# Layer 0 of a two-layer block: value tiles ahead of the score steps, query rotations ahead of the second-half norms, maxima units in pairs, the value bias on POOL

## The chip, the cores and the metric

The kernel runs on the 8 cores of one Trainium2 chip, as one launch. Every core computes layer 0 in full and its own eighth of layer 1. The time is device microseconds of the slowest core; three runs of the kernel before gave 416.82, 417.44 and 423.25 us, median 417.44.

## The reference

Two layers over x of 1024 tokens by 256. Only the attention of layer 0 is touched:

```
xn = layernorm(x)                                   # 1024 x 256
Q, K, V = xn W^T + b       (16 heads of 16)         # then rope on Q and K (pairs of columns turned by cos, sin)
s = softmax(causal(Q K^T / 4)) V                    # per head, over all 1024 tokens
x = x + (s Wo^T + bo) * silu(ffn0(xn))              # layer 0; layer 1 follows in the same form
```

## The kernel before

`attention0` writes a list of work by hand for each engine; semaphores order them. Tokens come in two halves of 512 (c = 0, 1), heads in groups of four.

**Number format.** Products in full precision are made of three passes: each operand is split into a high part (a cast) and a low part (operand minus high part), and `three_pass` adds hi*hi, hi*lo and lo*hi.

**Jobs of PE.** Each takes the next of seven PSUM banks in the order of `ring_jobs`, and waits until the job seven places earlier has been read out (`bank_free`):
- B0 to B4 turn the rope tables, X0 to X3 turn the normed tokens (two token tiles each; X2 and X3 are the second half, and need its norms, `normed(4..7)`, on DVE).
- J0 to J15 project: J(2u) and J(2u+1) are the columns of query or key set u, plain and with swapped pairs. On DVE `rope(j)` multiplies each with its table (L707); their sum is the rotated set. Sets 0 and 1 (keys and queries, first half, heads 0 to 7) are added on DVE (L712), sets 2 to 7 on POOL (L603). ACT makes the high part (`rotated_hi`, L485), DVE (sets 0 and 1, L717) or POOL (L609) the low part.
- Z(u) spreads set u over four banks, two heads per row block; it waits for all four banks first. ACT copies them to kz or qz (L492), DVE a part of sets 0 and 1 (L722).
- V0 to V7 are the value tiles: six matmuls of 256 columns and two more that add the bias through an identity (L349, L350). ACT copies each to vz (L501).
- S(n), 160 units: blocks of scores whose row maxima DVE reduces (L772). R(n): the scores once more, transposed, with the maxima taken off; ACT exponentiates (L559). The units of a group of four heads alternate between the rows 0 to 63 and 64 to 127 of the array. `negated` on POOL splits the maxima of a phase (12 or 28 units), and m(p) turns them.

**Order.** First the jobs of `BEFORE`, then steps: step n issues S(n) and, from step 39 on (`LAG`), R(n - 39), with J, Z, V and m at the steps that `J_STEP`, `Z_STEP`, `V_STEP` and `M_STEP` say, and `weighted` (probabilities times values) from step 45. So S stands alone in the steps 0 to 38; from step 39 on a unit of either parity stands beside one of the other. The other engines run through the same steps in the same order. POOL has a list of its own: `root(0)`, `root(1)`, mask casts, low parts of the value weights and bias, `weights_lo(1)`, then `rotated(2)`, `rotated(3)`, `negated(0)` and so on.

SP issues all loads at the start; layer 0's are complete before step 0. The later stages (feed-forward, layer 1) begin when `attention0` has ended.

Of the kernel before, what the change touches and what calls it, by code (L numbers as in the profile page):

```python
# [86 lines left out]
def attention0(nc, w, x0, xn_tok, xn_hi, xn_lo, ident, zero, qz, kz, vz, wv, diag_ident, diag_mask, diag_mask_t, att):  # L87
# [59 lines left out]

    ring_jobs = list(BEFORE)
    for step in range(STEPS):
        ring_jobs += [("S", step)] if step < ALL else []  # L150
        ring_jobs += [("R", step - LAG)] if 0 <= step - LAG < ALL else []
        ring_jobs += [("m", p) for p in range(NP) if M_STEP[p] == step]
        ring_jobs += [("J", j) for j in J_STEP if J_STEP[j] == step]
        ring_jobs += [job for u in Z_STEP if Z_STEP[u] == step for job in Z(u)]
        ring_jobs += [("V", t) for t in V_STEP if V_STEP[t] == step]
        ring_jobs += [("T", p) for p in range(NP) if T_STEP[p] == step]
    ring_index = {job: r for r, job in enumerate(ring_jobs)}

    with Scope(nc) as s:
# [88 lines left out]
        with nc.Block() as block:  # L248
# [24 lines left out]
            def _(pe):  # L273
# [65 lines left out]
                def values(t):  # L339

                    bank = bank_free(("V", t))
                    if t == 0:

                        pe.wait_ge(wv_lo_done, 2)
                        pe.wait_ge(v_hi_done, 3)
                    out = bank[:, 0:D]
                    three_pass(pe, out, [(xn_hi[:, k, tok(t)], xn_lo[:, k, tok(t)], wv["wv_hi"][:, k, :], wv["wv_lo"][:, k, :])
                                         for k in range(NK)], stop=False)
                    pe.matmul(out, wv["ident_r"][:, :], wv["bv_hi"][:, :], start=False, stop=False)  # L349
                    pe.matmul(out, wv["ident_r"][:, :], wv["bv_lo"][:, :], start=False, stop=True).then_inc(v_ready, 1)  # L350
# [88 lines left out]
                for kind, n in BEFORE:  # L439
                    if kind != "Z":  # L440
                        {"B": table_transposed, "X": norm_transposed, "J": project}[kind](n)
                    elif n % TP == 0:
                        spread(n // TP)
                for step in range(STEPS):
                    for _ in zip_longest(pieces(step) if step < ALL else (), scores(step - LAG) if 0 <= step - LAG < ALL else ()):
                        pass
                    for p in range(NP):
                        if M_STEP[p] == step:
                            maxima_transposed(p)
                    for j in J_STEP:  # L450
                        if J_STEP[j] == step:
                            project(j)
# [13 lines left out]
            def _(act):  # L466
# [111 lines left out]
            def _(pool):  # L578
# [22 lines left out]
                def rotated(u):  # L601
                    pool.wait_ge(terms_done, 2 * u + 2)
                    pool.tensor_tensor(rot[:, u % 2, :], terms[:, u % 2, 0, :], terms[:, u % 2, 1, :], ALU.add)\  # L603
                        .then_inc(rot_done, 1)
                    pool.wait_ge(r_hi_done, u + 1)
                    if u >= 2:
# [3 lines left out]
                        .then_inc(r_lo_done, 1)  # L610

# [19 lines left out]
                root(1)  # L631
# [3 lines left out]
                pool.wait_ge(v_hi_done, 2)  # L635
# [11 lines left out]
                pool.wait_ge(v_hi_done, 4)  # L647
# [7 lines left out]
            def _(dve):  # L655
# [39 lines left out]
                def rope(j):  # L695
# [66 lines left out]
                norm_lo(3)  # L762
# [3 lines left out]
                for step in range(STEPS):  # L766
                    if step < ALL:
# [6 lines left out]
                                          ALU.max).then_inc(max_done, 1)  # L774
                    for j in J_STEP:
# [847 lines left out]
def build(nc, a):  # L1623
    with Scope(nc) as s:
# [22 lines left out]
        with Scope(nc) as s0:  # L1647
# [206 lines left out]
```

## Time and profile before

The profiled execution took 416.2 us; the profile is of its slowest core, core 0.

| core | span us | mean granted clock | step 0 starts | step 39 starts |
|---|---|---|---|---|
| 0 | 414.6 | 0.942 | 33.4 | 93.1 |
| 1 | 406.2 | 0.957 | 32.5 | 86.7 |
| 2 | 408.4 | 0.962 | 34.9 | 89.4 |
| 3 | 410.0 | 0.950 | 32.5 | 88.1 |
| 4 | 405.5 | 0.962 | 32.4 | 86.9 |
| 5 | 410.2 | 0.963 | 33.9 | 88.2 |
| 6 | 409.0 | 0.961 | 33.5 | 92.2 |
| 7 | 406.5 | 0.962 | 33.4 | 88.0 |

On core 0 PE is busy for 367.0 us (89%), DVE 233.1, ACT 192.8, POOL 69.0. A granted clock of 1.00 is TensorE at 2.4 GHz, 0.50 at 1.2 GHz. The step columns are the first starts of the matmuls of L367 (maxima units) and L389 (scores).

### The profile page before, as it was taken

The numbers are of one execution on the slowest core, as the hardware profiler recorded it, in microseconds if no ns is written. First come the engines' busy times: TensorE is split into PE (matmuls) and PEld (weight loads), VectorE is DVE, ScalarE is ACT, GpSimd is POOL, SyncE is SP. The second block draws the span as 40 slices with busy tenths as digits, with TensorE's granted clock in tenths as the row PEclk, the third lists the DMA queues.
The fourth block names the chain that finished last, engine by engine and source line by source line (L and its number), as shares of the span: only waits on it lengthen the run. The fifth ranks groups of instructions, "written<-read, shape, count | busy, mean of one in ns | idle before, by whom it ended". The sixth has DMA issues, their size and how long they took to land. (4 is left out here: it accounts for less than half of the span.)

```text
span 414.6 us, 8055 instructions; the slowest of 8 cores (405.5 to 414.6 us)
## 1 busy us (share of the span) xinstructions
PE 367.0 (89%) x2480; PEld 254.0 (61%) x2480; DVE 233.1 (56%) x471; ACT 192.8 (46%) x389; POOL 69.0 (17%) x105
## 2 busy tenths in 40 slices
PE   0868999979999999997868789999699999799996
PEld 0745766647546365462538678888588557356765
DVE  4575464667877878771014674557835432576540
ACT  3433035456666766767744333424133522454430
POOL 5303242421000000000000540203323113000000
PEclk9975599979999999999995999999979999999999
DMA  6600000000000000000007997000000000500000
GB/s 157 171 0 2 0 2 2 3 0 2 4 2 3 4 2 4 2 3 4 0 2 238 324 337 299 0 2 1 2 1 2 2 0 2 202 2 0 1 2 13
DMA packets 7297, 18.63 MB, mean 45 GB/s; under 512 B 1236, under 2 KB 4952, under 8 KB 6488
## 3 DMA queue, kind: packets, MB, share of 16 engines
q1 hardware_dynamic: 7104, 18.04, 13.7%
q8 instruction: 22, 0.36, 0.4%
q14 instruction: 19, 0.16, 0.1%
q10 hardware_dynamic: 152, 0.07, 0.1%
HBM read 17.85 MB, written 0.13 MB: 43 GB/s over the span
## 5 line engine op out<-in xcount | busy, mean ns | idle before, releaser
L772 DVE TENSOR_REDUCE a_part<-a_ring 128x4 f32<-128x512 f32 (+1 forms) x160 | 93.2, 632 | 45.6 <-PE a_ring L375 34.4
L559 ACT ACTIVATE a_prob<-a_ring 128x512 f32<-128x512 f32 (+1 forms) x160 | 80.5, 556 | 37.1 <-PE a_ring L397 24.8
L367 PE MATMUL a_ring<-kz,qz 64*128 64x512 f32 (+3 forms) x192 | 65.6, 431 | 2.0 <-DVE qz L722 1.8
L389 PE MATMUL a_ring<-qz,kz 64*128 64x512 f32 (+3 forms) x192 | 62.5, 417 | 1.5 <-DVE a_part L772 1.4
L367 PEld LDWEIGHTS a_ring<-kz,qz 64*128 64x128 f32 x192 | 33.3, 196 | 32.0 <-issue 30.4
L418 PE MATMUL a_O<-a_prob,vz 128*32 128x512 f32 (+3 forms) x384 | 39.3, 495 | 4.1 <-ACT a_prob L559 4.0
L389 PEld LDWEIGHTS a_ring<-qz,kz 64*128 64x128 f32 x192 | 31.5, 186 | 13.4 <-issue 12.8
L372 PE MATMUL a_ring<-diag_mask,diag_ident 64*128 64x128 bf16 x128 | 28.2, 236 | 0.0
L397 PE MATMUL a_ring<-diag_mask_t,diag_ident 64*128 64x128 bf16 x128 | 25.8, 218 | 0.0
L1600 DVE TENSOR_REDUCE a_neg_max<-a_S 128x1 f32<-128x256 f32 (+3 forms) x16 | 13.2, 823 | 19.5 <-PE a_S L1502 19.5
L394 PE MATMUL a_ring<-diag_mask_t,diag_ident 64*128 64x64 bf16 x128 | 24.1, 201 | 0.0
L375 PE MATMUL a_ring<-diag_mask,diag_ident 64*128 64x64 bf16 x128 | 23.5, 195 | 0.0
L1500 PE MATMUL a_S<-kT,qT 128*128 128x512 f32 (+1 forms) x48 | 20.1, 528 | 3.7 <-ACT a_prob L1575 2.7
L1575 ACT ACTIVATE a_prob<-a_S,a_neg_max 128x256 f32<-128x256 f32 (+3 forms) x16 | 12.7, 794 | 22.1 <-DVE a_neg_max L1600 22.1
L1210 POOL TENSOR_TENSOR b_rot<-b_t 128x512 f32<-128x512 f32 x12 | 15.3, 1276 | 37.1 <-DVE b_t L1324 35.1
L1534 PE MATMUL a_O<-a_pT,first 128*128 128x512 f32 (+3 forms) x64 | 20.0, 436 | 0.7 <-DVE a_pT L1615 0.7
L81 PE MATMUL m_bank<-xn_hi,f_w_hi 128*128 128x512 f32 x48 | 18.8, 392 | 0.0
L81 PE MATMUL m_bank<-xn_lo,f_w_hi 128*128 128x512 f32 x48 | 18.8, 392 | 0.0
L81 PE MATMUL m_bank<-xn_hi,wf_lo 128*128 128x512 f32 x48 | 18.7, 389 | 0.0
L794 DVE RECIPROCAL a_rinv<-a_ring 128x16 f32<-128x16 f32 x8 | 2.1, 258 | 28.1 <-PE a_ring L435 27.9
L625 POOL CAST a_neg_parts<-a_neg 128x8 fp32r<-128x8 f32 x16 | 2.6, 193 | 91.0 <-DVE a_neg L785 91.0
L81 PE MATMUL a_ring<-xn_hi,w_hi 128*128 128x512 f32 x32 | 16.3, 509 | 1.3 <-DVE xn_lo L692 1.3
(216 smaller groups left out, 809.7 us busy)
## 6 DMA issues: line engine op xcount, KB each, us to landing
wf<-in_wf SPq DMA_DIRECT2D x6, 384.0 KB, 6.7
wq<-in_wq SPq DMA_DIRECT2D x1, 2048.0 KB, 27.2
a_wo<-in_wo SPq DMA_DIRECT2D x1, 2048.0 KB, 8.0
wd<-in_wd SPq DMA_DIRECT2D x1, 1792.0 KB, 25.6
wg<-in_wg SPq DMA_DIRECT2D x1, 1760.0 KB, 16.0
wu<-in_wu SPq DMA_DIRECT2D x1, 1760.0 KB, 21.2
first<-in_x_tok SPq DMA_DIRECT2D x4, 256.0 KB, 6.1
x_tok<-in_wkv SPq DMA_DIRECT2D x1, 1024.0 KB, 11.4
```

The lines of the kernel that those rows point to most:

```text
L81: last = pe.matmul(out, a, b, start=start and n == 0, stop=stop and n == 3 * len(terms) - 1, skip_group_check=not check)
L367: last = pe.matmul(bank[:, at:at + w_], qz[rows, i // QBLOCKS, pair, i % QBLOCKS * P:i % QBLOCKS * P + P], kz[rows, pair, k:k + w_], start ...
L372: pe.matmul(bank[:, at - P:at], diag_ident[rows, 0, :], diag_mask[rows, 0, :], start=False, stop=False)
L375: last = pe.matmul(bank[:, at - P // 2:at], diag_ident[rows, 1, :], diag_mask[rows, 1, P // 2:P], start=False, stop=True)
L389: last = pe.matmul(bank[:, at:at + w_], kz[rows, pair, j * P:j * P + P], qz[rows, q // HALF, pair, q % HALF:q % HALF + w_], start=True, st ...
L394: pe.matmul(bank[:, at:at + P // 2], diag_ident[rows, 0, :], diag_mask_t[rows, 0, 0:P // 2], start=False, stop=False)
L397: last = pe.matmul(bank[:, at:at + P], diag_ident[rows, 1, :], diag_mask_t[rows, 1, :], start=False, stop=True)
L418: last = pe.matmul(O[32 * hh:32 * hh + 32, q - c * HALF:q - c * HALF + w_], vz[:, j, HG * g + hh, :], prob[:, quad % RING, hh, at:at + w_] ...
L559: act.activation(prob[:, n // HG % RING, hh, 0:w_], bank_of(("R", n))[:, 0:w_], ACT.Exp, scale=SCALE0)\
L772: dve.tensor_reduce(part[:, c, g % 2, by_side(hh), slot:slot + w_ // P], bank_of(("S", step))[:, 0:w_].rearrange("p (b x) -> p b x", x=P), ...
L1500: pe.matmul(S[u % 2][:, at:to], qT[:, g, a, :, :].rearrange("p h i -> p (h i)"), kT[:, g, at:to], start=True, stop=to != n)
L1534: last = pe.matmul(O[:, a * P:QB * P], v[:, j, g * DH1:g * DH1 + DH1], pT[g % 2][:, j, a:QB, :].rearrange("p a c -> p (a c)"), start=j == ...
```

## The change

All of it is in `attention0` and the tiles that `build` hands to it.

1. V0 and V1 go behind J3, V2 and V3 behind Z0; B3, B4, X2 and X3 go into the steps 1 and 3, and with them `normed(4..7)`, `norm_lo(2..3)`, ACT's table copies, `norm_hi(2..3)` and `weights_hi(1)`. On DVE the ropes of sets 0 and 1 and their low parts stand ahead of the small norm steps.
2. J, Z and V4 to V7 get other steps.
3. The steps below 38 issue two maxima units every second step, their matmuls interleaved (`together`).
4. The value bias is no longer added by PE: POOL adds it to vz in place (`biased`). The casts of bias and identity, the bias's low part and the tiles for them go.
5. The sum of a rotated set is made on DVE for all sets; POOL keeps the low parts of sets 2 to 7. ACT's `rotated_hi(u)` comes two steps after J, not four.

```diff
-    BEFORE = [("B", 0), ("B", 1), ("X", 0), ("X", 1), ("B", 2)] + [("J", j) for j in range(4)] + Z(0) + \
-             [("B", 3), ("B", 4), ("X", 2), ("X", 3)] + Z(1)
-    J_STEP = {2 * u + n: 5 * u - 9 + n for u in range(2, NU) for n in range(2)}
-    Z_STEP = {u: J_STEP[2 * u + 1] + 8 for u in range(2, NU)}
-    V_STEP = {t: 5 * t + 3 for t in range(NT)}
+    BEFORE = [("B", 0), ("B", 1), ("X", 0), ("X", 1), ("B", 2)] + [("J", j) for j in range(4)] + [("V", 0), ("V", 1)] + Z(0) + \
+             [("V", 2), ("V", 3)] + Z(1)
+    B_STEP = {3: 1, 4: 1}
+    X_STEP = {2: 3, 3: 3}
+    J_STEP = {2 * u + n: 4 * u - 2 + n for u in range(2, NU) for n in range(2)}
+    Z_STEP = {u: J_STEP[2 * u + 1] + 9 for u in range(2, NU)}
+    V_STEP = {t: 8 * (t - TH) + 9 for t in range(TH, NT)}
...
+    def together(step):
+
+        if step < LAG - 1:
+            return () if step % 2 else (step, step + 1)
+        return (step,) if step < ALL else ()
+
...
@@ PE
-                                         for k in range(NK)], stop=False)
-                    pe.matmul(out, wv["ident_r"][:, :], wv["bv_hi"][:, :], start=False, stop=False)
-                    pe.matmul(out, wv["ident_r"][:, :], wv["bv_lo"][:, :], start=False, stop=True).then_inc(v_ready, 1)
+                                         for k in range(NK)]).then_inc(v_ready, 1)
...
-                        pe.wait_ge(v_out, NT)
-                        pe.wait_ge(vz_set, 1)
+                        pe.wait_ge(vz_set, 1 + NT)
...
-                    for _ in zip_longest(pieces(step) if step < ALL else (), scores(step - LAG) if 0 <= step - LAG < ALL else ()):
+                    for _ in zip_longest(*(pieces(n) for n in together(step)), scores(step - LAG) if 0 <= step - LAG < ALL else ()):
...
@@ ACT
-                act.activation(wv["bv_hi"][:, :], w["bv"][:, :], ACT.Copy).then_inc(v_hi_done, 1)
-                act.activation(wv["ident_r"][:, :], ident[:, :], ACT.Copy).then_inc(v_hi_done, 1)
                 rotated_hi(0)
+                value_out(0)
+                value_out(1)
                 rotated_hi(1)
                 operands_out(0)
-                table_out(3)
-                table_out(4)
-                norm_hi(2)
-                norm_hi(3)
+                value_out(2)
                 operands_out(1)
-                act.wait_ge(*w["w1_loaded"])
-                weights_hi(1)
+                value_out(3)
...
@@ POOL
                 def rotated(u):
-                    pool.wait_ge(terms_done, 2 * u + 2)
-                    pool.tensor_tensor(rot[:, u % 2, :], terms[:, u % 2, 0, :], terms[:, u % 2, 1, :], ALU.add)\
-                        .then_inc(rot_done, 1)
                     pool.wait_ge(r_hi_done, u + 1)
...
+                def biased(t):
+                    pool.wait_ge(v_out, t + 1)
+                    pool.tensor_tensor(vz[:, t, :, 0:DH0], vz[:, t, :, 0:DH0], w["bv"][:, :].rearrange("p (h d) -> p h d", h=H0), ALU.add)\
+                        .then_inc(vz_set, 1)
...
-                pool.tensor_tensor(wv["bv_lo"][:, :], w["bv"][:, :], f32(wv["bv_hi"][:, :]), ALU.subtract).then_inc(wv_lo_done, 1)
+                root(1)
+                for t in range(TH):
+                    biased(t)
                 weights_lo(1)
                 rotated(2)
+                biased(4)
                 rotated(3)
                 negated(0)
                 rotated(4)
+                biased(5)
                 rotated(5)
                 negated(1)
                 rotated(6)
+                biased(6)
                 rotated(7)
+                biased(7)
...
@@ DVE
-                    if u < 2 and swapped:
+                    if swapped:
...
                 rope(0)
                 rope(1)
+                rope(2)
                 rotated_lo(0)
+                rope(3)
                 for n in range(2, 6):
                     small(1, n)
-                for t in range(TH, NT):
-                    normed(t)
-                rope(2)
-                rope(3)
+                rotated_lo(1)
                 operand_out(0, 1)
-                rotated_lo(1)
                 operand_out(0, 3)
-                norm_lo(2)
-                norm_lo(3)
...
+                    if step < 2:
+                        normed(TH + 2 * step)
+                        normed(TH + 2 * step + 1)
+                    for b in X_STEP:
+                        if X_STEP[b] + 1 == step:
+                            norm_lo(b)
```

## Rows read from the trace of the kernel before

**Rows 1.** List of cores: span and mean granted clock.
```profile
core 0: 414.6 us, clock 0.942
...
core 5: 410.2 us, clock 0.963
```

**Rows 2.** Score line, cores 0, 1, 5; maxima line, cores 1, 5.
```profile
L389 PE MATMUL a_ring<-qz,kz x192: 277/427/790, 93.1 to 213.3; 64*128 64x512 f32 x96, 64*128 64x384 f32 x32, 64*128 64x128 f32 x32, 64*128 64x256 f32 x32
...
L389 PE MATMUL a_ring<-qz,kz x192: 277/427/790, 86.7 to 206.9; 64*128 64x512 f32 x96, 64*128 64x384 f32 x32, 64*128 64x128 f32 x32, 64*128 64x256 f32 x32
...
L389 PE MATMUL a_ring<-qz,kz x192: 277/426/790, 88.2 to 208.4; 64*128 64x512 f32 x96, 64*128 64x384 f32 x32, 64*128 64x128 f32 x32, 64*128 64x256 f32 x32
...
L367 PE MATMUL a_ring<-kz,qz x192: 217/415/792, 32.5 to 180.2; 64*128 64x512 f32 x96, 64*128 64x128 f32 x32, 64*128 64x384 f32 x32, 64*128 64x256 f32 x32
...
L367 PE MATMUL a_ring<-kz,qz x192: 218/415/792, 33.9 to 181.7; 64*128 64x512 f32 x96, 64*128 64x128 f32 x32, 64*128 64x384 f32 x32, 64*128 64x256 f32 x32
```

**Rows 3.** Timeline of core 0 ahead of step 0: start, length, work, idle before.
```profile
22.43 0.39 PE L81 MATMUL a_ring<-xn_hi,w_lo 128*128 128x512 f32 x1
...
24.26 1.38 DVE L686 TENSOR_SCALAR second<-first,n_mv,n_ln 128x256 f32<-128x256 f32 x4
...
26.55 1.08 PE L297 MATMUL a_ring<-ident,a_prob 128*128 128x128 f32 x4 [1.37 <-DVE a_prob L707]
...
32.41 1.40 DVE L722 TENSOR_SCALAR qz<-a_ring,zero 128x512 fp32r<-128x512 f32 x2
...
33.40 1.04 PE L367 MATMUL a_ring<-kz,qz 64*128 64x512 f32 x2 [1.82 <-DVE qz L722]
```

**Rows 4.** Groups by line, core 0, 33.4 to 93.1: busy, mean ns, idle.
```profile
L772 DVE TENSOR_REDUCE a_part<-a_ring 128x4 f32<-128x512 f32 (+1 forms) x39 | 23.5, 633 | 26.9 <-PE a_ring L375 20.9 <-PE a_ring L367 5.9
...
L707 DVE SCALAR_TENSOR_TENSOR a_prob<-a_ring,r_bias,r_tab 128x512 f32<-128x512 f32 x12 | 8.9, 742 | 0.0
...
L609 POOL TENSOR_TENSOR r_split<-a_prob,r_split 128x512 fp32r<-128x512 f32 x6 | 7.7, 1279 | 14.8 <-ACT r_split L485 14.8
```

**Rows 5.** Timeline of core 0 about step 39.
```profile
88.81 1.22 PE L334 MATMUL a_ring<-r_split,wo_hi 32*128 32x512 f32 x8 [2.48 <-POOL r_split L609]
...
90.20 2.42 ACT L492 ACTIVATE qz<-a_ring,zero 128x512 fp32r<-128x512 f32 x4 [3.19 <-PE a_ring L334]
...
94.19 2.25 ACT L559 ACTIVATE a_prob<-a_ring 128x512 f32<-128x512 f32 x4 [0.53 <-PE a_ring L397]
```

**Rows 6.** Stretches of cores 0, 0, 1, 5; PEclk is third last.
```profile
26.00:33.00 7.00, 4.18 (x20) 2.79 (x20) 5.47 (x9) 4.96 (x10) 0.00 (x0) 0.51 0.00 1
...
46.00:49.60 3.60, 3.60 (x10) 2.26 (x9) 1.42 (x3) 0.00 (x0) 1.26 (x1) 0.50 0.00 0
...
36.80:39.00 2.20, 2.20 (x10) 1.34 (x9) 1.35 (x2) 0.00 (x0) 0.00 (x0) 1.00 0.00 0
...
23.00:31.00 8.00, 4.14 (x32) 2.50 (x34) 6.67 (x15) 2.64 (x6) 0.00 (x0) 1.00 0.00 0
```

**Rows 7.** Core 0 at full clock: unit, projection, unit, value tile, two units.
```profile
56.58 0.50 PE L367 MATMUL a_ring<-kz,qz 64*128 64x512 f32 x1
...
57.11 0.50 PE L81 MATMUL a_ring<-xn_hi,w_hi 128*128 128x512 f32 x1
...
58.69 0.49 PE L367 MATMUL a_ring<-kz,qz 64*128 64x512 f32 x1
...
59.21 0.39 PE L81 MATMUL a_ring<-wv_hi,xn_hi 128*128 128x256 f32 x1
...
60.36 0.50 PE L367 MATMUL a_ring<-kz,qz 64*128 64x512 f32 x2
```

**Rows 8.** Timeline of core 1: POOL and DVE on two SBUF inputs.
```profile
18.99 1.29 POOL L636 TENSOR_TENSOR wv_lo<-first,wv_hi 128x512 fp32r<-128x512 f32 x1
19.05 1.77 DVE L712 TENSOR_TENSOR a_prob<-a_prob 128x512 f32<-128x512 f32 x1
...
26.14 0.69 DVE L712 TENSOR_TENSOR a_prob<-a_prob 128x512 f32<-128x512 f32 x1
```

More of the change, by code:

```diff
@@ L146, in attention0 @@
     width = lambda unit: sum(w for _, _, w in unit)
+    def together(step):
+        if step < LAG - 1:
+            return () if step % 2 else (step, step + 1)
+        return (step,) if step < ALL else ()
     ring_jobs = list(BEFORE)
     for step in range(STEPS):
-        ring_jobs += [("S", step)] if step < ALL else []
+        ring_jobs += [("S", n) for n in together(step)]
         ring_jobs += [("R", step - LAG)] if 0 <= step - LAG < ALL else []
         ring_jobs += [("m", p) for p in range(NP) if M_STEP[p] == step]
+        ring_jobs += [("B", n) for n in B_STEP if B_STEP[n] == step]
+        ring_jobs += [("X", b) for b in X_STEP if X_STEP[b] == step]
         ring_jobs += [("J", j) for j in J_STEP if J_STEP[j] == step]
@@ L342, in values @@
                     if t == 0:
-                        pe.wait_ge(wv_lo_done, 2)
-                        pe.wait_ge(v_hi_done, 3)
+                        pe.wait_ge(wv_lo_done, 1)
+                        pe.wait_ge(v_hi_done, 1)
                     out = bank[:, 0:D]
                     three_pass(pe, out, [(xn_hi[:, k, tok(t)], xn_lo[:, k, tok(t)], wv["wv_hi"][:, k, :], wv["wv_lo"][:, k, :])
-                                         for k in range(NK)], stop=False)
-                    pe.matmul(out, wv["ident_r"][:, :], wv["bv_hi"][:, :], start=False, stop=False)
-                    pe.matmul(out, wv["ident_r"][:, :], wv["bv_lo"][:, :], start=False, stop=True).then_inc(v_ready, 1)
+                                         for k in range(NK)]).then_inc(v_ready, 1)
                 def pieces(n):
@@ L440, in _ @@
                     if kind != "Z":
-                        {"B": table_transposed, "X": norm_transposed, "J": project}[kind](n)
+                        {"B": table_transposed, "X": norm_transposed, "J": project, "V": values}[kind](n)
                     elif n % TP == 0:
@@ L449, in _ @@
                             maxima_transposed(p)
+                    for n in B_STEP:
+                        if B_STEP[n] == step:
+                            table_transposed(n)
+                    for b in X_STEP:
+                        if X_STEP[b] == step:
+                            norm_transposed(b)
                     for j in J_STEP:
@@ L523, in _ @@
                 act.activation(wv["wv_hi"][:, :, :], w["wv"], ACT.Copy).then_inc(v_hi_done, 1)
-                act.activation(wv["bv_hi"][:, :], w["bv"][:, :], ACT.Copy).then_inc(v_hi_done, 1)
-                act.activation(wv["ident_r"][:, :], ident[:, :], ACT.Copy).then_inc(v_hi_done, 1)
                 rotated_hi(0)
+                value_out(0)
+                value_out(1)
                 rotated_hi(1)
                 operands_out(0)
-                table_out(3)
-                table_out(4)
-                norm_hi(2)
-                norm_hi(3)
+                value_out(2)
                 operands_out(1)
-                act.wait_ge(*w["w1_loaded"])
-                weights_hi(1)
+                value_out(3)
                 for step in range(STEPS):
+                    for n in B_STEP:
+                        if B_STEP[n] == step:
+                            table_out(n)
+                    for b in X_STEP:
+                        if X_STEP[b] == step:
+                            norm_hi(b)
+                    if step == X_STEP[3] + 1:
+                        act.wait_ge(*w["w1_loaded"])
+                        weights_hi(1)
                     for u in range(2, NU):
-                        if J_STEP[2 * u + 1] + 4 == step:
+                        if J_STEP[2 * u + 1] + 2 == step:
                             rotated_hi(u)
@@ L630, in _ @@
                 root(0)
-                root(1)
                 pool.wait_ge(*w["diag_loaded"])
@@ L634, in _ @@
                     pool.tensor_copy(to, src).then_inc(masks_done, 1)
-                pool.wait_ge(v_hi_done, 2)
+                pool.wait_ge(v_hi_done, 1)
                 pool.tensor_tensor(wv["wv_lo"][:, :, :], w["wv"], f32(wv["wv_hi"][:, :, :]), ALU.subtract).then_inc(wv_lo_done, 1)
-                pool.tensor_tensor(wv["bv_lo"][:, :], w["bv"][:, :], f32(wv["bv_hi"][:, :]), ALU.subtract).then_inc(wv_lo_done, 1)
+                root(1)
+                for t in range(TH):
+                    biased(t)
                 weights_lo(1)
                 rotated(2)
+                biased(4)
                 rotated(3)
@@ L645, in _ @@
                 rotated(6)
+                biased(6)
                 rotated(7)
-                pool.wait_ge(v_hi_done, 4)
+                biased(7)
+                pool.wait_ge(v_hi_done, 2)
                 pool.tensor_tensor(w["wo_lo"][:, :, :], w["wo"], f32(w["wo_hi"][:, :, :]), ALU.subtract).then_inc(wo_lo_done, 1)
@@ L774, in _ @@
                                           ALU.max).then_inc(max_done, 1)
+                    if step < 2:
+                        normed(TH + 2 * step)
+                        normed(TH + 2 * step + 1)
+                    for b in X_STEP:
+                        if X_STEP[b] + 1 == step:
+                            norm_lo(b)
                     for j in J_STEP:
@@ L1653, in build @@
             vz = s0.sb("vz", [P, NT, H0, 2 * DH0], F32)
-            wv = {"wv_hi": s0.sb("wv_hi", [P, NK, D], F32R), "wv_lo": s0.sb("wv_lo", [P, NK, D], F32R),
-                  "bv_hi": s0.sb("bv_hi", [P, D], F32R), "bv_lo": s0.sb("bv_lo", [P, D], F32R),
-                  "ident_r": s0.sb("ident_r", [P, P], F32R)}
+            wv = {"wv_hi": s0.sb("wv_hi", [P, NK, D], F32R), "wv_lo": s0.sb("wv_lo", [P, NK, D], F32R)}
             raw = first[:, 0:NT * D].rearrange("p (k c) -> p k c", k=NK)
```

## The prediction

> **What bounds the kernel now.** I read the list of cores first: the time is that of the slowest core, and in the profiled execution that is core 0 with 414.6 us, then core 5 with 410.2 [rows 1]. The execution counts 416.2 us, so 1.6 us lie around the span; the median of the three runs, 417.44, is 1.2 us above it, and I add nothing for that. Then the starts of two lines, core by core, which cut the span into three: the work ahead of step 0 (first maxima matmul, L367), the steps 0 to 38, and everything from step 39 on (first score matmul, L389). Step 39 begins at 93.1 us on core 0, 86.7 on core 1 and 88.2 on core 5 (the first starts in [rows 2]). What follows it is alike (321.5, 319.5 and 322.0 us), and the change touches nothing there but one wait. So the question is when step 39 starts, and on which core last.
>
> Ahead of step 0 the timeline shows waits: PE's last projection matmul of layer 0 starts at 22.43, and step 0 at 33.40, 11 us later, of which PE works about half: it stands 1.37 us ahead of a table transposition, which needs a bank that DVE frees at its place behind the second-half norms, and 1.82 us for the operands copied by DVE (L722) [rows 3]. In the steps PE is the bound: in 59.7 us DVE has 39 maxima of 633 ns and 12 rotations' first halves of 742 ns, so it works little more than half of the stage [rows 4]. At the end PE waits 2.48 us for POOL's low parts of the last query (L609) [rows 5].
>
> TensorE's clock is the third thing to see. Core 0 runs at 1.2 GHz (granted 0.50) from 26 us until shortly after 49.6; core 1 is back at 2.4 GHz from 36.8 on [rows 6]. In every core it fell after the idle times ahead of step 0 (core 5 as the latest, beyond 31 us [rows 6]), and none rose before the first projection of the steps. Core 0's 59.7 us for the steps against core 1's 54.3 (86.7 less its step 0 at 32.5) is what 13 us more at half clock cost: 5.4 us.
>
> **Ahead of step 0.** V0 and V1 go where PE waits after J3, V2 and V3 behind Z0. I follow DVE on core 0, whose order sets the end: J3's result at 22.8; its rotation with rope(3) 0.74 and the add 0.69 end at 24.7; the four small norm steps, 1.1; the low part of the query (rotated_lo(1)), 0.69, ends at 26.5; first copy, 0.74, to 27.3; Z1 needs that copy's bank, 0.25 + 0.7, to 28.3; copy (1,1) to 29.2; step 0 at 29.5. Removed from ahead of it are four norms (1.38 together [rows 3]), two norm_lo, four transposition jobs, which come back inside the steps. Gain 3.9 us at full clock, some 2.5 if Z0 and Z1 run at half clock or POOL's bias adds hold DVE up; I take **3.6**, step 0 at 29.8 on core 0, 30.3 on core 5 (33.9 [rows 2]).
>
> **The steps 0 to 38 at full clock.** Unit prices: a projection 1.58 (57.11 to 58.69), two in a row 3.0 (the change to 64-row matmuls between them falls away), a value tile 1.15 with its two bias matmuls (59.21 to 60.36) and 0.9 without, one maxima unit 0.53 (56.58 to 57.11). Where two units happen to stand side by side, their 512-wide matmuls take 0.50 together, as long as one alone [rows 7]: they use different rows of the array. Pairing leaves 20 slots of the 29 that 39 units take now: 9 x 0.53 = 4.8 us less for PE. Four value tiles go (4.6) and two bias matmuls of four (1.0); four transposition jobs come in (2.5). PE has some 8 us less to do, about 38.5 us (12 projections 18, pairs 10, four value tiles 3.6, six Z 4, the rest 2.9).
> DVE goes the other way: 24.7 + 8.9 + 0.6 now, plus six adds (0.69 each [rows 8], 4.1; on POOL now), four norms (1.4), two norm_lo (1.4): 41 us. So **DVE comes level with PE**, through seven banks, and the order of waits decides. By legs, with 0.1 to 0.3 us per hand-over:
> 1. Step 0 to J4: J4 waits for norm_lo(3), and DVE has ahead of it five maxima (3.2), four norms (1.4), two norm_lo (1.4) and the entry (1.2): **7.2**. PE's B, X and eight units fit beside it.
> 2. J4 to m(0). J4 to J7 with four units and V4: 7.7. Then a new wait. POOL's list has rotated(3) ahead of negated(0), and rotated(3) now needs the rope of J7, issued at step 11, while PE asks for m(0) at step 15, only one pair and J8 later. From step 12's issue: units 0.6, maximum 0.64, rope 0.74, add 0.69, ACT's high part 0.6 (as a copy of its size [rows 5]), POOL's low part 1.28 [rows 4], negated 0.7 (four operations on 8 columns: estimate), hand-overs 0.7: 6.0, against 2.7 of PE work. PE stands **3.2** there; before, J7 was issued at step 7 and PE had plenty of work between. Leg 13.6.
> 3. m(0) to Z5: seven projections, seven pairs, four Z, two V: 18.6 of PE, and seven hand-overs to DVE of 0.5 to 0.8, where a pair, Z or V needs the bank that the rope of the projection before has to free: 23.2.
> 4. Z5 to step 39: no projection is left, DVE has 11 maxima and the last rope and add, 8.5: 8.1.
> Sum **52**. At the same clock before needs about 51 (54.3 less 2 for core 1's 4 us at half clock and 1 for the tail's). Steps 0 to 38 thus gain nothing by themselves: PE's 8 us go into waits for DVE.
>
> **Clock.** In the new order PE still idles 1.6 us ahead of Z1 and 1.1 ahead of step 0, then does transpositions and short units for 7 us, so I expect the fall in most cores, though later than now. At half clock leg 1 takes 3 us more, and part of J4 to J5 1.5 more: **4.5**; bounds 0 (no fall) and 10 (half clock into J7, the length that core 0 shows). But J4 and J5 now stand back to back, and core 1 rose within its first projection, so I expect the rise there in every core, and no core that stays down for 16 us after step 0.
> **After step 39.** Z7's four copies on ACT (2.42) and wo_hi (0.64) now come right before the first exponentials, which started 1.1 us after step 39 [rows 2, 5] and will start about 2.8 after: **1.0** of it on PE. POOL's bias adds (no such row; at most the 1.29 of a subtraction twice as wide [rows 8], at least half of it) are eight in place of six adds; weighted(0) waits for the last, ten steps later: free. ACT loses two casts: free. `root(1)` comes behind the value weights' low part on POOL and ends 3 us before its use; group 1's weight splits (six casts on ACT, six subtractions on POOL) move behind X3, and J8, their first reader, comes two projections and more later: free. SP's queue is not touched.
>
> **Sum.** Core 0: 29.8 + 52 + 4.5 + 1 = 87.3 in place of 93.1, span 408.8. Core 5: 30.3 + 57.5 = 87.8 in place of 88.2, span 409.8; the other cores below. Slowest 409.8, plus 1.6, plus 1.1 because the slowest of eight clock histories will lie over the typical one: **412.5 us**, 1.2% under the median; its own range is 408 to 417.
>
> **A rule that speaks against the change.** On core 1 a DVE add of two SBUF tiles that began 0.06 us after a POOL subtraction took 1.77 us in place of 0.69, and ended half a microsecond after POOL did [rows 8]: DVE stood still meanwhile. The Trainium skill (SBUF — State Buffer, Who interferes with whom) says that a VectorE instruction with two SBUF inputs and a GpSimd instruction that reads SBUF share a read interface and exclude each other; the trace agrees. Six such adds are moved to DVE, and eight bias adds are given to POOL. By my schedule POOL is between jobs at each of the six (its low part of the query before ends 1 to 3 us earlier), so I put nothing down; if they met every time it would cost 6 x 1.08 = 6.5 us.
>
> **Rivals.**
> *The clock holds* (20%): V0 to V3 fill the wait, PE stays at 2.4 GHz up to J4, and the 4.5 us don't arise. Core 5 starts step 39 at 83.3, span 405.3, time 407. For it: core 5 kept its clock beyond 31 us in spite of idle times. Against: all eight fell.
> *The clock falls again at m(0)* (13%): 3.2 us idle there are longer than any gap that preceded a fall now. J9 to Z5 is 18.6 us of full-clock PE work; half clock through two thirds of it adds 12.4, of which the waits of that leg (4.6) hide some 2.5: 10 us, time 422.5, slower than before. It decides once it costs 5 us, from about four of the seven projections at half clock on.
> *Adds meet POOL each time* (7%): 412.5 + 6.5 + 0.7 = 420.
> *Forecast* 60%.
> The range takes in the first rival's lower part and the third: 404 to 420. A measurement tells a change of this kernel from none at about 2%, 8.3 us: faster by that (under 409.1) holds most of the first rival and the low end of the forecast, 0.21; slower (over 425.8) the upper end of the second, 0.04.
>
> **What would show it.** Step 0 at 29 to 31 us on all cores; DVE busy over 75% of the steps; PE waiting about 3 us for POOL (L628's tile) at m(0); a granted clock back at 1.00 by the end of J5 on every core; step 39 at 86 to 89 everywhere. The forecast is wrong if DVE's hand-overs in leg 3 are hidden (PE runs ahead by seven banks, 3 us less), if the clock never falls, or if it falls at each new wait.

## The result, and the profile after

The changed kernel takes **422.9 us** (median of four runs, 421.01 to 423.78), against 417.13 for the kernel before on the same chip: ratio **1.0151, 95% interval 1.0107 to 1.0195**. It is slower, by less than the 2% named above, and 2.9 us beyond the upper end of the range given, 420. The time is that of the rival to which the prediction gave 13% (clock falls again at m(0), 422.5). Comparisons leave disturbed runs out (the medians below count every run); two of the kernels below have too few others for a ratio, and of those only the traces are used.

The list of cores of the profiled execution, which counts 421.0 us (before: [rows 1]):
```profile
core 0: 416.9 us, clock 0.926
core 1: 405.9 us, clock 0.962
...
core 3: 419.5 us, clock 0.927
```
Core 1, whose clock stood highest, ends 13.6 us ahead of core 3. I read core 0, as ahead of the prediction; core 3, the slowest, repeats its story some 2 us later. The score line on cores 3, 0 and 1 (its last figures are the first and the last start):
```profile
L397 PE MATMUL a_ring<-qz,kz x192: 277/442/792, 92.0 to 219.0; 64*128 64x512 f32 x96, 64*128 64x384 f32 x32, 64*128 64x128 f32 x32, 64*128 64x256 f32 x32
...
L397 PE MATMUL a_ring<-qz,kz x192: 277/442/792, 89.8 to 216.7; 64*128 64x512 f32 x96, 64*128 64x384 f32 x32, 64*128 64x128 f32 x32, 64*128 64x256 f32 x32
...
L397 PE MATMUL a_ring<-qz,kz x192: 277/439/772, 82.6 to 206.0; 64*128 64x512 f32 x96, 64*128 64x384 f32 x32, 64*128 64x128 f32 x32, 64*128 64x256 f32 x32
```
Step 39 begins on core 0 at 89.8 in place of 93.1, so the loss lies behind it: the scores take 126.9 us (89.8 to 216.7), where they took 120.2 on all three cores of [rows 2]. Behind step 39 core 0 needs 327.1 us in place of 321.5. The eight cores say the same: the median of their starts of step 39 is about 88 us in both kernels, so the steps gained nothing, and the scores take 123.4 to 127.3 us, where seven of the eight took 120.2 to 120.5 before.

The timeline of core 0 ahead of step 0 (before: [rows 3]):
```profile
22.74 1.87 POOL L629 TENSOR_TENSOR vz<-vz,bv 128x256 f32<-128x256 f32 x2 [2.93 <-ACT vz L514]
...
23.24 0.69 DVE L699 TENSOR_TENSOR n_ln<-n_ln 128x4 f32<-128x4 f32 x1
24.04 0.60 DVE L701 TENSOR_TENSOR n_ln<-n_ln 128x4 f32<-128x4 f32 x1
...
26.73 0.74 PE L344 MATMUL a_ring<-r_split,wo_hi 32*128 32x512 f32 x8 [1.60 <-DVE kz L747]
...
28.67 0.89 PE L375 MATMUL a_ring<-kz,qz 64*128 64x512 f32 x2 [1.21 <-DVE qz L747]
```
Step 0 at 28.67, with the waits of 1.60 and 1.21 us that stand in the prediction as 1.6 and 1.1. The timeline of core 0 about J4 (37.45) and m(0):
```profile
37.45 0.47 PE L81 MATMUL a_ring<-xn_hi,w_hi 128*128 128x512 f32 x1 [1.54 <-DVE xn_lo L717]
...
48.80 0.69 DVE L737 TENSOR_TENSOR a_prob<-a_prob 128x512 f32<-128x512 f32 x1
...
49.64 0.63 ACT L498 ACTIVATE r_split<-a_prob 128x512 fp32r<-128x512 f32 x1 [4.16 <-DVE a_prob L737]
...
50.81 1.26 POOL L624 TENSOR_TENSOR r_split<-a_prob,r_split 128x512 fp32r<-128x512 f32 x1 [3.42 <-ACT r_split L498]
52.02 0.32 POOL L645 CAST a_neg_parts<-a_neg 128x8 fp32r<-128x8 f32 x2
52.35 0.37 POOL L648 TENSOR_TENSOR a_neg_parts<-a_neg,a_neg_parts 128x8 fp32r<-128x8 f32 x2
...
52.97 0.37 PE L435 MATMUL a_ring<-ident,a_neg_parts 128*32 128x128 f32 x1 [3.72 <-POOL a_neg_parts L648]
```
This is the new wait, link by link: add, high part, low part, the two halves of negated(0), m(0). POOL had idled 3.42 us, and the order of its list kept negated(0) behind rotated(3). Eight cores wait 3.7 us here. Stretches of core 0 (PE's busy time stands behind the comma, PEclk third from the end):
```profile
28.70:37.50 8.80, 7.26 (x53) 5.52 (x53) 6.29 (x13) 4.29 (x12) 2.64 (x5) 0.66 0.01 3
...
52.00:65.80 13.80, 12.39 (x55) 8.92 (x56) 4.68 (x7) 3.48 (x7) 2.66 (x7) 0.51 0.01 2
66.00:78.00 12.00, 9.83 (x61) 6.33 (x60) 7.68 (x15) 6.16 (x12) 3.24 (x7) 1.00 0.01 1
78.00:89.80 11.80, 9.54 (x48) 5.15 (x47) 8.23 (x13) 6.30 (x12) 2.73 (x4) 0.69 0.01 1
89.80:99.70 9.90, 9.90 (x84) 7.18 (x82) 5.22 (x9) 6.38 (x12) 1.85 (x3) 0.51 0.01 2
99.70:112.00 12.30, 12.13 (x140) 7.45 (x138) 9.96 (x19) 7.79 (x18) 0.69 (x4) 1.00 0.01 3
191.00:202.00 11.00, 10.07 (x48) 3.24 (x51) 0.68 (x2) 5.95 (x13) 0.00 (x0) 0.53 0.01 4
...
28.70:89.80 61.10, 50.98 (x274) 34.51 (x275) 37.44 (x65) 21.75 (x45) 15.83 (x25) 0.75 0.01 2
```
The clock falls between step 0 and J5, in the wait at m(0) (it is down from 52 to 65.8, through work that keeps PE 90% busy), ahead of step 39 with the first ten microseconds of the scores (0.51, PE busy all the time), and at 191 for ten more. Before, core 0's scores began at half clock too, but for 1.2 us only; their first ten microseconds then:
```profile
93.10:103.00 9.90, 9.90 (x131) 7.55 (x130) 6.89 (x13) 6.74 (x16) 1.85 (x3) 0.94 0.01 2
```
On every core the clock is down right behind m(0), for 3 to 14 us; within 24 to 112 us the eight cores spend 20.5 to 41 us at half clock, against 13.6 to 34.1 before.

Groups of core 0 between step 0 and step 39 (before: [rows 4]):
```profile
L793 DVE TENSOR_REDUCE a_part<-a_ring 128x4 f32<-128x512 f32 (+1 forms) x38 | 22.4, 629 | 18.2 <-PE a_ring L383 13.8 <-PE a_ring L375 4.3
...
L732 DVE SCALAR_TENSOR_TENSOR a_prob<-a_ring,r_bias,r_tab 128x512 f32<-128x512 f32 x12 | 8.9, 745 | 4.7 <-PE a_ring L81 4.6
...
L737 DVE TENSOR_TENSOR a_prob<-a_prob 128x512 f32<-128x512 f32 x6 | 4.2, 692 | 0.6
...
L629 POOL TENSOR_TENSOR vz<-vz,bv 128x256 f32<-128x256 f32 x5 | 3.6, 730 | 5.7 <-ACT vz L514 5.7
```
And the timeline of core 0 about step 39 (before: [rows 5]):
```profile
81.32 0.59 PE L375 MATMUL a_ring<-kz,qz 64*128 64x512 f32 x2 [0.93 <-DVE a_prob L732]
82.72 0.89 PE L375 MATMUL a_ring<-kz,qz 64*128 64x512 f32 x2 [0.81 <-DVE a_part L793]
...
84.69 0.58 PE L81 MATMUL a_ring<-wv_hi,xn_hi 128*128 128x256 f32 x1
...
88.01 1.23 PE L344 MATMUL a_ring<-r_split,wo_hi 32*128 32x512 f32 x8 [0.52 <-DVE a_part L793]
...
92.21 2.23 ACT L577 ACTIVATE a_prob<-a_ring 128x512 f32<-128x512 f32 x4
```
PE waits for DVE three times in its last ten microseconds ahead of step 39, 2.3 us in all, with short 32- and 64-row matmuls and one value tile, V7 (84.69), between; the 1.23 us of the last row of L344, against 0.74 at full clock, already show the fall. The last row is the first exponentials, 2.4 us behind step 39 (about 2.8 forecast).

### The profile page after: what moved, and what is told of

It reads as the page before. It is cut to its first block and busy times, and to the rows that moved or that the text cites. A ratio compares the mean times of both kernels' runs of the same rounds, so it can differ in the third digit from the quotient of the medians.

```text
span 419.5 us, 8035 instructions; the slowest of 8 cores (405.9 to 419.5 us)
## 1 busy us (share of the span) xinstructions
PE 365.7 (87%) x2464; PEld 251.2 (60%) x2464; DVE 238.1 (57%) x477; ACT 192.4 (46%) x387; POOL 66.5 (16%) x106
## 5 line engine op out<-in xcount | busy, mean ns | idle before, releaser
L577 ACT ACTIVATE a_prob<-a_ring 128x512 f32<-128x512 f32 (+1 forms) x160 | 80.7, 557 | 41.8 <-PE a_ring L405 26.7
L397 PE MATMUL a_ring<-qz,kz 64*128 64x512 f32 (+3 forms) x192 | 66.4, 447 | 1.6 <-DVE a_part L793 1.4
L375 PE MATMUL a_ring<-kz,qz 64*128 64x512 f32 (+2 forms) x192 | 63.0, 449 | 3.6 <-DVE a_prob L732 1.6
L425 PE MATMUL a_O<-a_prob,vz 128*32 128x512 f32 (+3 forms) x384 | 42.5, 531 | 3.0 <-ACT a_prob L577 2.9
L397 PEld LDWEIGHTS a_ring<-qz,kz 64*128 64x128 f32 x192 | 33.3, 201 | 16.1 <-issue 15.6
L405 PE MATMUL a_ring<-diag_mask_t,diag_ident 64*128 64x128 bf16 x128 | 26.9, 226 | 0.0
L380 PE MATMUL a_ring<-diag_mask,diag_ident 64*128 64x128 bf16 x128 | 26.3, 246 | 0.0
L402 PE MATMUL a_ring<-diag_mask_t,diag_ident 64*128 64x64 bf16 x128 | 25.1, 209 | 0.0
L383 PE MATMUL a_ring<-diag_mask,diag_ident 64*128 64x64 bf16 x128 | 22.0, 202 | 0.0
L1132 ACT ACTIVATE f_h_hi<-f_hh 128x512 fp32r<-128x512 f32 x12 | 7.6, 633 | 20.9 <-DVE f_hh L1275 18.9
## 6 DMA issues: line engine op xcount, KB each, us to landing
wu<-in_wu SPq DMA_DIRECT2D x1, 1760.0 KB, 20.5
```

Source lines behind the costliest of these rows:

```text
L375: last = pe.matmul(bank[:, at:at + w_], qz[rows, i // QBLOCKS, pair, i % QBLOCKS * P:i % QBLOCKS * P + P], kz[rows, pair, k:k + w_], start ...
L380: pe.matmul(bank[:, at - P:at], diag_ident[rows, 0, :], diag_mask[rows, 0, :], start=False, stop=False)
L383: last = pe.matmul(bank[:, at - P // 2:at], diag_ident[rows, 1, :], diag_mask[rows, 1, P // 2:P], start=False, stop=True)
L397: last = pe.matmul(bank[:, at:at + w_], kz[rows, pair, j * P:j * P + P], qz[rows, q // HALF, pair, q % HALF:q % HALF + w_], start=True, st ...
L402: pe.matmul(bank[:, at:at + P // 2], diag_ident[rows, 0, :], diag_mask_t[rows, 0, 0:P // 2], start=False, stop=False)
L405: last = pe.matmul(bank[:, at:at + P], diag_ident[rows, 1, :], diag_mask_t[rows, 1, :], start=False, stop=True)
```

## The experiments

Ten kernels; c2 and e2 were measured twice. **Theory:** PE's wait at m(0), made by the order of POOL's list, brings the clock down, and DVE-bound steps at the end bring it down again, across step 39 into scores where PE is the bound. **Rivals:** the wait costs only its own 3.7 us; the loss is DVE's added load, or the pairing; a busier PE would be slower, not faster. Ratios are against the kernel before on the same chip, and the half-clock time is that of the eight cores within 24 to 112 us.

| kernel | median of all runs, us | ratio (95%) | step 39 | half clock |
|---|---|---|---|---|
| changed | 422.9 | 1.0151 (1.0107–1.0195) | 82.6–92.0 | 20.5–41 |
| a1 | 413.48 | 0.9891 (0.9848–0.9933) | 77.9–83.4 | 13.6–23.9 |
| a2 | 415.72 | 0.9983 (0.9952–1.0013) | 85.4–87.7 | 23.9 |
| a3 | none | none | 82.2–86.8 | 23.9–34.1 |
| b1 | 421.1 | 1.0111 (1.0094–1.0127) | 92.7–97.5 | 31–44 |
| c1 | 410.25 | 0.9808 (0.9687–0.9929) | 79.1–85.6 | 3.4–13.7 |
| c2, first | 407.19 | 0.9708 (0.9553–0.9863) | 77.9–83.1 | 0–10.2 |
| c2, again | 412.2 | 0.9708 (0.9612–0.9805) | 79.4–81.7 | 0–3.4 |
| e1 | 420.73 | 0.9964 (0.9737–1.0192) | 79.2–88.3 | 13.6–30.7 |
| e2, first | 411.45 | 0.9740 (0.9542–0.9938) | 74.3–80.1 | 10.2–20.5 |
| e2, again | 410.32 | 0.9751 (0.9672–0.9830) | 75.4–81.3 | 10.2–23.9 |
| f1 | 406.75 | 0.9593 (0.9479–0.9708) | 76.6–81.5 | 0 |
| b2 | none | none | 83.6–85.6 | 0 |

**a1, the wait removed.** Two entries of POOL's list change places.
```diff
-                rotated(3)
                 negated(0)
+                rotated(3)
                 rotated(4)
```


> The changed kernel with one swap in POOL's list: negated(0) ahead of rotated(3). Theory 1 (the clock: PE stands 3.7 us ahead of m(0), TensorE then falls to 1.2 GHz at 47 to 55 us on every core, and on cores 0, 1, 3, 4 and 5 stays there for 7 to 13 us): the wait goes and the fall with it, step 39 starts 5 to 9 us earlier, time 414 to 418. Theory 2 (DVE is the bound of the steps, so a wait of PE is given back by the next one): step 39 moves by under 2 us, time 421 to 424.

Measured: 2.6% less than the changed kernel, by the two ratios; 1.1% faster than before. On its slowest core, 5, m(0) follows without a wait, and the clock is full there (a timeline row; then stretches of the same core, then its score line):
```profile
50.56 0.27 PE L435 MATMUL a_ring<-ident,a_neg_parts 128*32 128x128 f32 x1
```
```profile
48.00:56.00 8.00, 6.85 (x53) 4.59 (x52) 6.98 (x11) 2.22 (x5) 2.76 (x7) 1.00 0.02 5
...
80.00:90.00 10.00, 8.61 (x73) 6.47 (x72) 6.88 (x12) 7.87 (x16) 2.65 (x5) 0.69 0.01 2
```
```profile
L397 PE MATMUL a_ring<-qz,kz x192: 277/439/772, 83.4 to 207.5; 64*128 64x512 f32 x96, 64*128 64x384 f32 x32, 64*128 64x128 f32 x32, 64*128 64x256 f32 x32
```
Six of the eight cores still fall between 51 and 67, for 3 to 7 us at a time, and the fall at step 39 stays: about ten microseconds on most cores, scores 124.1 us. 2.6% is 10.8 us, three times the wait, so the wait is the cause but not by its length alone.

**a2, the wait kept and filled.** POOL's order as in the changed kernel; sixteen matmuls into a bank that nobody reads yet stand ahead of m(0).
```diff
+def fill(n):
+    for _ in range(n):
+        pe.matmul(O[:, :], xn_hi[:, 0, tok(0)], xn_hi[:, 0, 0:HALF], start=True, stop=True)
 def maxima_transposed(p):
+    if p == 0:
+        fill(16)
```


> The changed kernel with 16 matmuls of 128x512 into a bank that nothing reads, ahead of PE's wait for m(0); they add 3.7 us of PE work where PE stands 3.7 us, and leave all other work and its order alone. The result is the reference's. Theory 1 (the clock falls because PE stands there): no fall at 47 to 55 us, the steps behind it run at 2.4 GHz, time 417 to 420 in spite of more work. Theory 2 (waits for DVE and POOL alone): no gain, 423 to 424. If the fall comes in spite of it, the idle time at m(0) is not its cause.

Measured: 1.7% under the changed kernel, some 7 us, for 3.8 us *more* work on PE. Core 3, the timeline at m(0), then stretches about it:
```profile
50.51 3.79 PE L433 MATMUL a_O<-xn_hi 128*128 128x512 f32 x16
54.41 0.27 PE L441 MATMUL a_ring<-ident,a_neg_parts 128*32 128x128 f32 x1
```
```profile
50.50:54.40 3.90, 3.79 (x17) 2.84 (x16) 2.87 (x5) 0.63 (x1) 1.92 (x5) 1.00 0.01 2
54.40:68.00 13.60, 11.33 (x77) 7.91 (x77) 6.86 (x12) 5.01 (x10) 1.96 (x2) 0.87 0.01 2
```
m(0) comes no earlier, 24.3 us after step 0 (30.1) as in the changed kernel, but the clock is 1.00 through the fill and 0.87 behind it, where the changed kernel's core 0 had 0.51. This shows the clock: of the 10.8 us between the changed kernel and a1, some 7 are the clock behind the wait, and the rest (0.9%, 3.8 us) is about the wait itself, 3.7.

**b1, the wait put into the kernel before.** There m(0) is asked for three steps earlier, so that PE must wait.
```diff
-    M_STEP = [FIRST[p] + COUNT[p] + 3 for p in range(NP)]
+    M_STEP = [FIRST[p] + COUNT[p] + (3 if p else 0) for p in range(NP)]
```


> The kernel before, with the transposition of the first maxima, m(0), at step 12 in place of 15: PE then stands about 3 us for POOL, as the changed kernel does, with all else in the old order. Theory 1: the clock falls within 4 us behind it on most cores, and the time rises by more than the wait, to 422 to 427. Theory 2: it rises by the 3 us at most, 417 to 420.

Measured: 1.1% slower, 4.8 us: 1.9 more than the wait itself, but less than the theory asked for (422 or more). Core 0, the timeline at m(0), then stretches about it:
```profile
60.05 0.37 PE L428 MATMUL a_ring<-ident,a_neg_parts 128*32 128x128 f32 x1 [2.94 <-POOL a_neg_parts L628]
```
```profile
53.00:56.00 3.00, 3.00 (x26) 2.09 (x26) 1.98 (x5) 1.63 (x4) 1.28 (x1) 1.00 0.00 0
56.00:60.00 4.00, 1.11 (x6) 0.43 (x4) 1.35 (x2) 1.69 (x4) 1.89 (x5) 0.97 0.01 2
60.00:62.00 2.00, 1.95 (x5) 1.59 (x6) 0.00 (x0) 0.27 (x1) 0.00 (x0) 0.50 0.00 0
```
Full clock ahead of a wait of 2.94 us, half clock behind it, on all eight cores. Six of them fall again ahead of step 39 and stay down across it to 107–112 us, where that fall had ended by 88 to 103 in the kernel before; what brings about this second fall was not tried. So one such wait makes the old order slower too.

**a3, a1 with the last value tile at step 38**, to put work into the DVE-bound end.
```diff
-    V_STEP = {t: 8 * (t - TH) + 9 for t in range(TH, NT)}
+    V_STEP = {t: 8 * (t - TH) + 9 + 5 * (t == NT - 1) for t in range(TH, NT)}
```


> As a1, and V7 at step 38, right ahead of the first scores, as in the kernel before, in place of step 33. The changed kernel runs at 1.2 GHz from 79 to 85 us until 91 to 102, the kernel before only some 6.5 us on most cores. Theory 1 with the tail (a stretch of full-width matmuls right behind Z7 brings the clock back): half clock about step 39 shorter by 5 to 8 us, time 2 to 4 us under a1. Rival (the length of that stretch is set by DVE's lag, not by where V7 stands): the same as a1 within 1 us.

A miss. There is no ratio, but the trace decides: the fall comes some 5 us ahead of step 39 on nearly every core, where it came at step 39 on most cores of a1, and lasts some 20 us in place of ten. That V7 was missed where it had stood, between PE's waits behind Z6, is my reading and was not tried by itself.

**c1, a1 with four matmuls that nobody reads after each of steps 28, 30, 32, 34 and 36.**
```diff
                 values(t)
+    if step in (28, 30, 32, 34, 36):
+        fill(4)
```


> a1 (negated(0) ahead of rotated(3)) with four matmuls of 128x512 into a bank that nothing reads behind the work of each of the steps 28, 30, 32, 34 and 36: 4.5 us of PE work at full clock, where PE stands for DVE's maxima; the result is the reference's. a1 runs at 1.2 GHz for about 10 us about step 39 (80 to 90 us) on all cores, about 17 on two of them. Theory 1 (that fall comes from PE's idle time in the steps 28 to 38, and its rise is late because the first score steps hold no full-width matmuls): no fall there, step 39 at most 1 us later, the time behind it 3 to 5 us shorter, 409 to 412 in all. Rival (the first score steps hang on ACT, whose first exponentials come 2.7 us after step 39, so the clock there is hidden): 413 to 416, the added work paid.

**c2, c1 with the waits ahead of step 0 and J4 filled too**: five matmuls ahead of Z1, four ahead of step 0, six ahead of J4; run twice.
```diff
+    if u == 1:
+        fill(5)
...
+fill(4)
 for step in range(STEPS):
...
+    if j == 4:
+        fill(6)
```


> c1 and in addition 5 such matmuls ahead of Z1's wait, 4 ahead of step 0 and 6 ahead of J4's wait, where PE stands 1.6, 1.2 and 1.5 us. Theory 1: the falls at 29 to 43 us go as well (7 and 3 us at half clock on cores 0, 3 and 5 of a1), the slowest cores come down to the others: 1 to 3 us under c1. Rival (legs up to J4 are DVE's chain alone, so the clock there costs nothing): the same as c1 or 1 us more.

> c2 once more, beside the others on one chip: 403 to 408, 2 to 3.5% under the kernel before; theory 1 needs it at least 1% under e2 less the worth of the adds (about 0.5%).

Measured: 1.9% and, in both runs of c2, 2.9% under before. c1's interval overlaps a1's; c2's second doesn't. That second run was also expected at least half a per cent under e2; it is 0.4 (0.9708 against 0.9751), and these intervals meet. The traces are clear. The score line of c1, core 0:
```profile
L397 PE MATMUL a_ring<-qz,kz x192: 277/419/502, 84.9 to 204.6; 64*128 64x512 f32 x96, 64*128 64x384 f32 x32, 64*128 64x128 f32 x32, 64*128 64x256 f32 x32
```
and of c2, core 5, with its maxima line:
```profile
L401 PE MATMUL a_ring<-qz,kz x192: 277/419/502, 79.9 to 199.6; 64*128 64x512 f32 x96, 64*128 64x384 f32 x32, 64*128 64x128 f32 x32, 64*128 64x256 f32 x32
...
L379 PE MATMUL a_ring<-kz,qz x192: 218/415/502, 30.1 to 173.1; 64*128 64x512 f32 x96, 64*128 64x128 f32 x32, 64*128 64x384 f32 x32, 64*128 64x256 f32 x32
```
Both take 119.7 us for the scores, and the longest of their matmuls is 502 ns in place of 792. Put beside the rows above, the length of the scores follows the half clock within them: none, 119.7 (c1, c2); one stretch of ten microseconds, 124.1 (a1, core 5); two, 126.9 (the changed kernel, cores 0 and 3). c2's 49.8 us from step 0 to step 39 (core 5) are the steps at full clock. The added matmuls fill waits and add work at once; c1 doesn't tell which of the two keeps the clock up.

**e1, a1 with one unit to a step as before.**
```diff
-            return () if step % 2 else (step, step + 1)
+            return (step,)
```


> a1 with one maxima unit at each step, as the kernel before has it, in place of two at every second; the other moves stay. By the sum of the prediction PE has 4.8 us more to do, and DVE is level with it. Theory 1 (PE's idle time is what costs, through the clock): single units fill idle time of PE, step 39 under 2 us later, 412 to 416. Rival (pairs carry the gain, PE being the bound): 416 to 419.

Inconclusive: 0.9737 to 1.0192 takes in both answers. Step 39 came at 85 to 88 us on seven of eight cores, later than in a1, with more half clock; on two cores (2 and 3) the granted clock stood at 0.81 between the falls. What pairing is worth stays open.

**e2, a1 with the sums of sets 2 to 7 back on POOL**; run twice.
```diff
+                    pool.wait_ge(terms_done, 2 * u + 2)
+                    pool.tensor_tensor(rot[:, u % 2, :], terms[:, u % 2, 0, :], terms[:, u % 2, 1, :], ALU.add)\
+                        .then_inc(rot_done, 1)
...
-                    if swapped:
+                    if u < 2 and swapped:
```


> a1 with the sums of the sets 2 to 7 back on POOL, as before: DVE has six adds of 0.69 us less, the chain from rope to Z grows by about 0.7 us, POOL has six of 1.28 more. If DVE is the bound of the steps (rival): step 39 2 to 4 us earlier, 409 to 412. If the waits between the engines are the bound: 412 to 417.

> e2 once more, without fill: 405 to 412, 1 to 2.5% under the kernel before.

Measured: 0.9740 and 0.9751; the second interval ends below a1's. Step 0 to step 39 takes 46 to 50 us, where a1 needs 49.5 to 53.2. The ten microseconds of half clock at step 39 stay.

**f1, e2 with all the fills of c2.**


> e2 (negated(0) first, sums of the sets 2 to 7 on POOL) with the fill matmuls of c2. e2 still had about 20 us at 1.2 GHz on every core but one, c2 nearly none. If the clock and DVE's load are separate costs, this is the fastest of all: step 39 at 75 to 78 us on all cores, 400 to 404. If with the clock up the steps hang on DVE's and POOL's chains in either form: the same as c2 within 1 us.

The best version: **4.1% under before**, 0.9479 to 0.9708. Stretches of its slowest core, 6:
```profile
33.00:81.50 48.50, 45.59 (x302) 30.64 (x302) 34.12 (x60) 22.90 (x48) 23.57 (x31) 1.00 0.01 2
81.50:204.00 122.50, 112.31 (x1204) 63.69 (x1201) 76.06 (x142) 85.44 (x178) 5.94 (x27) 1.00 0.01 3
```
Full clock from step 0 to the end of the scores; PE is busy 94% of the steps and DVE 70%. The steps take 48.0 us on every core, where they took 49.8 in c2 (core 5) with the sums on DVE. The gains of fills (c2 over a1, 1.8%) and sums (e2 over a1, 1.4%) add up to about f1's 3.0%.

**b2, the kernel before with its own waits filled** (6 matmuls ahead of Z0, 5 ahead of the last table transposition, 3 and 7 ahead of the last norm transposition and step 0, 10 ahead of Z7):
```diff
+    fill({0: 6, NU - 1: 10}.get(u, 0))
...
+    fill(5 if n == 4 else 0)
...
+    fill(3 if b == 3 else 0)
...
+fill(7)
 for step in range(STEPS):
```


> The kernel before with nothing but fill matmuls where PE stands: 6 ahead of Z0's wait, 5 ahead of B4, 3 ahead of X3, 7 ahead of step 0, 10 ahead of Z7. Theory 1: the old order loses its 20 to 30 us at 1.2 GHz per core, in which PE is busy for most: 406 to 411, as good as the reordered kernel a1. Rival (the old order hangs on its chains, not on the clock): within 1% of the kernel before.

There is no ratio. The trace shows full clock from 24 to 112 us on all cores, step 0 at 32.7 to 34.6 and 51.0 us to step 39: the old order at full clock, which the prediction put at about 51. What part of f1's gain the old order would have had with fills alone stays open. By one execution of each, the slowest core takes 414.6 us before, 409.6 in b2 and 402.6 in f1, and step 39 starts 4 to 7 us earlier in f1 than in b2. By these, the fills alone gave 5 of f1's 12 us.

## Why the prediction was wrong

Core 0, whose sum stands in the prediction, leg by leg (its starts are in the rows above; Z5 starts at 79.65):

| leg | predicted, clock term in brackets | measured | off |
|---|---|---|---|
| step 0 | 29.8 | 28.7 | −1.1 |
| to J4 | 7.2 (+3.0) | 8.8 | −1.4 |
| to m(0) | 13.6 (+1.5) | 15.5 | +0.4 |
| to Z5 | 23.2 (0) | 26.7 | +3.5 |
| to step 39 | 8.1 (0) | 10.15 | +2.05 |
| behind step 39 | 321.5 + 1.0 | 327.1 | +4.6 |
| span | 408.8 | 416.9 | +8.1 |

**The step that failed is the paragraph Clock**, with the 4.5 that it gave the sum. It took one fall, ahead of J4, and expected the clock to stay up from J5 on. That fall (two short ones on core 0) was even overpriced: core 1, whose clock stayed up until 47 us, took 6.8 and 13.9 us for the legs to J4 and to m(0), core 0 8.8 and 15.5, so it cost 3.6. But it named a wait of 3.2 us for PE at m(0) and let the clock pass over it: the wait came (3.72), and the clock fell there on every core. Then it called Z5 to step 39 DVE-bound, so with PE waiting, and again charged no fall; the clock was down across step 39, and the term *After step 39* (1.0, for ACT's copies) measured 5.6. The rows off by 3.5, 2.05 and 4.6 are these two falls, and the one at 191. The legs themselves were priced well: at full clock the one to Z5 takes 22.6 us (c2, core 5) for 23.2, the next 8.6 (a1, core 4) for 8.1. Core 3 ends 2.6 us behind core 0, and the median lies 1.9 us above the profiled execution; the 1.1 given for the spread was small for both.

**The rival's number was right, its place only in part.** It priced 10 us within J9 to Z5. Measured are 3.5 there, 2.05 in the last leg and 4.6 behind step 39, some 10 in all, so that 422.5 came out is in part luck. Half clock costs less where PE would have waited for DVE anyway (3.5 us for 14 behind m(0)) than in the scores, where PE is the bound (4.4 for ten, a1 against c1). Its chance of 13% was too low, since the prediction itself said that 3.2 us "are longer than any gap that preceded a fall now".

**What held.** Step 0 at 28 to 31 us on all cores (29 to 31 forecast). DVE's small norm steps cost it nearly a microsecond that was not in the sum (below), and it still came early. The wait at m(0), by its chain: 3.72 for 3.2. DVE's load in the steps: maxima of 629 ns, rotations of 745 and adds of 692, as priced; but 37.44 of 61.1 us is 61%, not over 75%. The steps took 61 us, and the 41 us of the sum were too many: 39 maxima at their mean of 633 ns make the 24.7 in it, where the row of [rows 4] has 23.5 busy. (Another reading was off, without weight: core 1 of the kernel before rose at 36.7 us, right behind its first projection, not within it.) With the fills and without the wait at m(0), the steps take 49.8 us (c2); the prediction's 52 less its 3.2 is 48.8. POOL's bias adds at 730 ns lie within their bounds.

**The rival of the port** (adds meet POOL each time) is false: the six adds of the steps took 692 ns on average, none of them the 1.77 us of [rows 8]. Ahead of step 0 POOL's adds met other work of DVE: the norm steps at L699 and L701 took 0.69 and 0.60 us while POOL ran a pair of bias adds (22.74 to 24.61). The same steps took 0.16 each in the kernel before, with POOL idle, and on core 5 of the changed kernel, where POOL was done at 23.94, the second took 0.16 (core 0 before, then core 5):
```profile
23.18 0.16 DVE L674 TENSOR_TENSOR n_ln<-n_ln 128x4 f32<-128x4 f32 x1
23.45 0.16 DVE L676 TENSOR_TENSOR n_ln<-n_ln 128x4 f32<-128x4 f32 x1
...
22.06 1.88 POOL L629 TENSOR_TENSOR vz<-vz,bv 128x256 f32<-128x256 f32 x2 [1.34 <-ACT vz L514]
...
24.07 0.16 DVE L701 TENSOR_TENSOR n_ln<-n_ln 128x4 f32<-128x4 f32 x1
```
The Trainium skill (SBUF — State Buffer, Who interferes with whom) names a read interface that VectorE with two SBUF inputs shares with GpSimd; these rows agree.

**Moving the sums to DVE** was put at no gain for the steps, since DVE comes level with PE. e2 shows more: with the order of POOL mended, the sums on DVE cost 1.4%. With the clock up they cost 1.8 us (c2 against f1), 0.4%; the rest goes along with the clock: six of a1's cores fall between 51 and 67 us and none of e2's does.

**Right for which reason?** That the change would not gain 2% was right, and the mechanism of each wait too; the sign was wrong because clock and waits were added as separate terms, when the wait at m(0) set the clock of the work behind it.

Not settled: what pairing is worth (e1), and why four cores of the changed kernel fall again for ten microseconds at about 191 us (and two more for three), where the last of the eight transpositions of maxima waits only 0.7 us for POOL.

## What to carry to other kernels

When a change makes TensorE wait for three microseconds in one place, price the wait and then the work behind it at the half clock (for 3 to 14 us here, and again ahead of the scores); of the 10.8 us between the changed kernel and a1, the wait was 3.8 and the clock some 7. Look at the order of a helper engine's list before moving work past it: two entries swapped were worth 2.6% here. Where a wait cannot be removed, a few matmuls that nobody reads may pay: a2 did 3.8 us more of them and was 7 us faster.

## What the runs showed of the hardware that was not expected

- A TensorE that is always busy can stay at half clock: core 0 was busy for 9.90 of the 9.90 us behind step 39, at 0.51, and then went on with the same kind of work at 1.00 (12.13 of 12.30 us). A fall ahead of the scores was the dearer one here: 4.4 us for ten at half clock, against 3.5 for 14 behind m(0).
- Work that nobody reads can shorten a kernel: f1 gives PE 35 matmuls more than e2 and stands at 0.9593 against 0.9751 (these intervals meet; those of c2's second run and a1 do not).
- DVE's tiniest instructions, four elements to a partition, are held up by POOL as its large ones are: 0.69 us in place of 0.16 (L699 after, L674 before), and 0.16 again where POOL has just ended (L701, core 5).
